# A hybrid block kernel on one core: unread TensorE products in the attention's maxima stretch and at the end of the first feed-forward

## The edit

Behind each of the first 54 score groups (all 40 of head 0, and 14 of head 1) TensorE computes one more group of four products with full 512 columns, into a bank of `ps_o` that nobody reads and that the first real product into it starts afresh. Behind the last group of chunk 0 there are eight such groups, and behind the last of chunk 1 four. This is done in both attentions. Each unread group uses operands of head 0 that are already loaded. At the feed-forward's end, after its last product, TensorE computes eight unread f32 products with 512 columns (`keep_warm`, one product recorded as two instructions) into a bank whose last reader has been waited for.

```diff
@@ mamba_out_ffn, tensor engine, behind the loop over chunks
                 last.then_inc(f2_ready, 1)
+            pe.wait_ge(o_read, NC)
+            keep_warm(pe, pso[:, :], g, act1[:, 0, :], 8)
@@ attention, tensor engine, item(h, n)
                 last.then_inc(q_ready, 1)
+                if NQ * h + n < NQ + LEAD:
+                    unread(8 if n + 1 == q_begins[1] and h == 0 else 4 if n + 1 == q_begins[2] and h == 0 else 1)
+
+            def unread(times):
+                for _ in range(times):
+                    for r in range(4):
+                        pe.matmul(ps_o[32 * r:32 * r + 32, 1, :], q_op[0][0:NR, part(0, r)], k_op[0][0:NR, 0:CH],
+                                  start=True, stop=True, skip_group_check=True)
```

## What the kernel has to compute

```python
# first block, at its end
r  = rmsnorm(y @ out_proj_w.T + x_norm) * norm_w
x += rmsnorm(gelu(r @ ffn_w1.T + b1) @ ffn_w2.T + b2 + r) * ffn_norm_w
# next step: mixture of experts on layernorm(x)
# attention (both of them), causal
q, k, v = heads(layernorm(x) @ Wq), heads(... @ Wk), heads(... @ Wv)
x += softmax(mask(scale * q @ k.T [+ bias])) @ v @ Wo
```

## The kernel as it stood

| what | value |
|---|---|
| time, median of 3 runs | 1951.91 us (1950.62 to 1955.39) |
| the profiled execution, its time / its span | 1949.34 / 1947.4 us |
| TensorE busy (matmul) | 1826.1 us, 94% |
| VectorE, ScalarE, GpSimd busy | 1566.8, 1213.3, 525.1 us |
| mean granted TensorE clock | 0.969 |
| granted clock, 500 to 505, 505 to 510, 510 to 540, 545 to 550 us (first attention) | 1.00, 0.72, 0.50, 1.00 |
| granted clock, 1455 to 1460, 1460 to 1490, 1490 to 1495, 1495 to 1500 us (second attention) | 0.61, 0.50, 0.63, 1.00 |
| granted clock, 290 to 295, 295 to 300, 300 to 305, 305 to 310 us (feed-forward's end, experts' start) | 1.00, 0.56, 0.50, 0.92 |
| TensorE's first score group of the interleaved part begins | 537.67 us and 1485.57 us |

### Its profile

How to read it: one execution, slowest core, us unless ns; L and a number is a source line. 1 busy time by engine, 2 the same in 40 slices (tenths; PEclk the granted TensorE clock), 3 DMA queues, 4 the chain that set the end, 5 groups by cost and what they waited for, 6 DMA issues and landing times. The chain is left out here.

```text
span 1947.4 us, 49261 instructions
## 1 busy us (share of the span) xinstructions
PE 1826.1 (94%) x19070; PEld 1005.3 (52%) x19070; DVE 1566.8 (80%) x3442; ACT 1213.3 (62%) x2417; POOL 525.1 (27%) x524
## 2 busy tenths in 40 slices
PE   6899987999799999999999988999979999999987
PEld 2555564444355555555444435555544555555554
DVE  6999965666889998996656569999668999999855
ACT  4798624122278887887422247987443888888855
POOL 0799920000200000004000006999430000000042
PEclk9999998999699999999999999999996999999999
DMA  5122200210312222222031111222021232232200
GB/s 169 65 98 87 87 1 15 82 51 28 115 26 52 52 52 51 52 40 42 1 83 49 44 45 56 98 97 88 1 75 55 50 56 56 56 56 56 32 23 23
DMA packets 58309, 110.18 MB, mean 57 GB/s; under 512 B 18935, under 2 KB 28676, under 8 KB 56668
## 3 DMA queue, kind: packets, MB, share of 16 engines
q1 hardware_dynamic: 57788, 106.51, 21.1%
q10 hardware_dynamic: 288, 0.52, 0.1%
HBM read 90.38 MB, written 16.22 MB: 55 GB/s over the span
## 5 line engine op out<-in xcount | busy, mean ns | idle before, releaser
L1831 ACT ACTIVATE a_probs<-a_ps_k 128x512 f32<-128x512 f32 (+3 forms) x1280 | 599.3, 544 | 216.4 <-PE a_ps_k L1730 135.1
L1712 PE MATMUL a_ps_q<-a_k_op,a_q_op 84*32 84x512 bf16 (+7 forms) x5120 | 537.7, 366 | 22.5 <-DVE a_maxes L1892 9.6
L1895 DVE TENSOR_REDUCE a_maxes<-a_ps_q 128x1 f32<-128x512 f32 x768 | 504.4, 686 | 66.4 <-PE a_ps_q L1712 63.7
L1726 PE MATMUL a_ps_k<-a_q_op,a_k_op 87*32 87x512 bf16 (+7 forms) x5120 | 514.9, 352 | 3.4 <-ACT a_probs L1831 2.7
L1748 PE MATMUL a_ps_o<-a_probs,a_vh 128*32 128x512 f32 (+3 forms) x2752 | 316.7, 505 | 0.8 <-ACT a_probs L1831 0.8
L1712 PEld LDWEIGHTS a_ps_q<-a_k_op,a_q_op 72*32 72x32 bf16 (+1 forms) x5120 | 188.2, 97 | 170.3 <-DVE a_maxes L1895 69.4
L1726 PEld LDWEIGHTS a_ps_k<-a_q_op,a_k_op 75*32 75x32 bf16 (+1 forms) x5120 | 185.2, 96 | 128.7 <-ACT a_probs L1831 76.9
L1892 DVE CUSTOM_DVE_ANT_0 a_ps_q<-a_ps_q,all_c_mask_q 128x128 f32<-128x128 f32 (+3 forms) x512 | 248.3, 496 | 4.1 <-PE a_ps_q L1712 3.0
L1153 ACT ACTIVATE e_silu<-e_psg,all_me_b 128x512 f32<-128x512 f32 x128 | 87.8, 687 | 228.8 <-PE e_psg L1085 228.8
L1236 DVE SCALAR_TENSOR_TENSOR e_mid<-e_psv,all_me_b,e_silu 128x512 f32<-128x512 f32 x128 | 95.7, 749 | 127.6 <-PE e_psv L1087 123.7
L1976 POOL CAST a_max_parts<-a_neg_max 128x16 bf16<-128x16 f32 x32 | 6.3, 198 | 705.9 <-DVE a_neg_max L1900 705.9
(11 more groups left out here) (304 smaller groups left out, 2899.7 us busy)
## 6 DMA issues: line engine op xcount, KB each, us to landing
e_w_rows<-e_comb SPq DMA_DIRECT2D x64, 256.0 KB, 3.2
a_q_op<-a_q_parts SPq DMA_DIRECT2D x30, 288.0 KB
a_k_op<-a_k_parts SPq DMA_DIRECT2D x30, 288.0 KB
m0st_c_rows<-m_c_rows SPq DMA_DIRECT2D x16, 512.0 KB
m0st_later<-m_c_rows SPq DMA_DIRECT2D x16, 512.0 KB
m1st_c_rows<-m_c_rows SPq DMA_DIRECT2D x16, 512.0 KB
m1st_later<-m_c_rows SPq DMA_DIRECT2D x16, 512.0 KB
a_outputs<-a_o_sb SPq DMA_DIRECT2D x448, 18.0 KB
```

Of the source, the lines that this page charges most:

```text
L1712: last = pe.matmul(ps_q[32 * r:32 * r + 32, use % QB, 0:width], q_op[h % SLOT][0:NR, part(t, r)], k_op[h % SLOT][0:NR, kc * CH:kc * CH + w ...
L1726: last = pe.matmul(ps_k[32 * r:32 * r + 32, b % KB, 0:width], k_op[h % SLOT][:, part(j, r)], q_op[h % SLOT][:, c * CH + first:c * CH + fir ...
L1831: act.activation(probs[:, n % PSLOT, 0:width], ps_k[:, b % KB, 0:width], ACT.Exp).then_inc(exp_done, 1)
L1895: dve.tensor_reduce(found, bank, AX.X, ALU.max).then_inc(q_read, 1)
```

## A guess before measuring

It took VectorE to bound the maxima stretch and half-clock TensorE the work just behind it. Gains of 3.0, 3.5 and 0.4 us in the attentions and 2.4 in the feed-forward made 9.3 us: 1942.6 us, between 1938.5 and 1948.5.

## Timing with the edit

About level: a run takes 0.44% more time than it did.

| | before | after |
|---|---|---|
| time, median of 19 runs each | 1952.46 us (1948.01 to 1956.62) | 1964.27 us (1945.82 to 1985.40) |
| ratio, 95% interval | | 1.0044 (1.0028 to 1.0061) |
| the profiled execution, time / span | 1949.34 / 1947.4 us | 1985.40 / 1983.5 us |
| mean granted TensorE clock, profiled execution | 0.969 | 0.963 |
| stretch of head 0's maxima (first score group to first `ps_k` product), first / second attention | 32.2 / 31.4 us | 46.2 / 45.9 us |

The kernel became slower, and its executions now spread over 39.6 us instead of 8.6. The ratio is taken without the four longest executions, the profiled one among them; here the spread is the change's own doing, so both are shown: with all 19 the median is 11.8 us, or 0.60%, above.

The account below looks back on a forecast made before the run.

Parts of the forecast that it names:

- the maxima stretch is bound by VectorE at 0.60 us a bank: Maxima stretch of both attentions: VectorE takes about 0.60 us per 512-column bank, TensorE 0.43 a group; maxima gain almost nothing.
- filling the short gaps would make the clock rise in the first chunks: Both attentions' maxima: unread groups leave slow TensorE no gap, so its clock rises from 0.50; two groups then take 0.43 us.
- the price of the low clock lies behind the stretch, and 3.0 and 3.5 us come back with the clock: Behind the maxima, TensorE bounds at half speed; full clock saves 3.0 us in the first attention, 3.5 in the second.
- the first banks of the chunks: Attentions: first banks of a chunk come about 0.2 us sooner, 0.4 us in all.
- the feed-forward's products give 2.4 us net: Feed-forward's end: eight products hold the clock; experts' transposes and first products shrink 2.6 us, 0.2 back for later block end.
- The way to the other side: Maxima stretches: clock falls in micro-gaps, some 30 banks per attention cost 0.26 us more, 16 in all; 1965 us; slower 0.07.

## Looking back

### Why the prediction was wrong

**The main cause.** The unread groups did not bring TensorE's clock back, and at half clock they cost more than VectorE's slack. In the profiled execution after the change the granted clock falls to 0.50 (1.2 GHz) 1.7 and 2.7 us into the maxima stretch of the two attentions and stays there to the stretch's end, with TensorE busy 4.9 to 5.0 of 5 us. A score group with its unread one then takes 0.85 us against VectorE's 0.60 a bank, and the stretch takes 46.2 and 45.9 us instead of 32.2 and 31.4. With all 128 rows of the array in use in each unread product, and nothing else changed but their operands, the clock was 1.00 throughout, the stretches took 31.1 and 30.9 us, and the kernel 1943.50 us, 0.45% less than before, where the change itself took 1964.27 us beside 1952.46. With 256 columns instead of 512 in each unread product the clock stayed at 0.50 too, and the stretches took 34.9 and 34.6 us.

**That the maxima stretch is bound by VectorE at 0.60 us a bank: right.** Where the clock was held, VectorE was busy 5.00 of 5 us with two groups of TensorE to each bank (second attention of an execution with the attention's part of the change alone, stretch 31.0 us).

**That filling the short gaps would make the clock rise in the first chunks: wrong, and the step that failed.** It took the gaps, seen beside a clock of 0.50 at 95% busy, for the reason of the low clock. With the gaps gone the clock, once fallen, stayed low as long as products of 72 or 84 rows and 32 columns were all that ran. In the first attention, before and after the change, it rose only some 7 us after the products of the interleaved part had begun, among them ones of 128 rows: from 537.67 us to about 544.7 before, and from 553.86 to about 560.6 after, behind some 44 us of work at half clock without a gap. In all eleven profiled attentions in which the clock stayed at 0.50 through the stretch, it rose 1.1 to 3.9 us behind the first product of probabilities with v (128 rows, f32, 32 columns), and in none ahead of it. With whole-array products as the unread ones, it fell at about 510 us and was back some 3 us later. The Trainium skill, "TensorE: Matmul & The Clock Gate", section "What's actually happening", has it that "the default state is throttled, and activity releases the throttle"; the trace here shows that being busy, by the profile's count, was not enough of it for some 44 us.

**That the price of the low clock lies behind the stretch, and 3.0 and 3.5 us come back with the clock: borne out in kind and about in size, where the clock is held.** With the 128-row products the first attention took 437.2 us from its first score group to the experts' first transposes, and the second, to its last score group, 389.3. Before it was 441.6 and 392.9, and in the execution with the feed-forward's products alone, whose attention is the same code, 438.7 and 395.5: one attention varies by some 3 us, but the sum of the two hardly does, 834.5 and 834.2 us, against 826.5. That is some 8 us, where 6.9 was forecast (3.0, 3.5, and 0.4 for the first banks of the chunks). The whole kernel came to 1943.50 us with these products, where 1942.6 was forecast for the change.

**That the feed-forward's products give 2.4 us net: borne out in some executions, not shown in the kernel's time.** Alone they measured 1.0002 (0.9989 to 1.0015). They held the clock over the block's end in all six profiled executions that have them (0.96 to 1.00 where it was 0.50, transposes 0.63 us instead of 1.09). In four of the six, the change's own and that of these products alone among them, it dipped to about 0.7 just behind, and the first product pair took 2.08 us in those two, as before (2.07). In the other two, with the 128-row products and with one unread group everywhere instead of eight and four behind chunks 0 and 1, it was 1.00 there too: the pair took 1.13 and 1.12 us, and the stretch from the feed-forward's last 32 products to the attention's first score group was 214.9 and 215.1 us, against 217.7 and 217.6 in the two executions without the feed-forward's products. Those 2.6 us or so are what was forecast; with the dip the stretch was 217.1 to 218.5 us, the longer ones with a first dip within those 32 products. What decides between the two stays open.

**The way to the other side: it named the cost, unread groups paid at half clock, but its time was met by luck.** It said 1965 us by a clock that falls back in short gaps, at 8 us for each attention, and gave all of "slower" 0.07. The median came to 1964.27 us, with the clock down though the gaps were gone. The price was too low: where the clock fell, the stretch took 14.0 and 14.5 us more. The 64 unread groups (52 single, 8 and 4) are 27 us of TensorE at 0.43, and only part fits into VectorE's slack, the more so as those behind narrow diagonal groups are 512 columns wide too. And the median execution, by its mean clock of 0.977, is likely one in which the clock fell in one attention and not in both: the attention's part alone in such an execution had 0.978 and 1958.87 us. About half the real price, taken for two attentions, and the real price, paid in one, come to nearly the same time.

**The spread was not foreseen.** Whether the clock falls while the first chunks' operands are awaited differs between executions: one execution of the attention's part alone had it at 0.50 in the first attention (stretch 45.7 us) and at 1.00 in the second (31.0 us), from the same code. The second attention took 20.0 us less there than where the clock had fallen. No, one or two such falls would give the three groups of executions seen: 1945.82 to 1953.30 us, 1956.16 to 1969.20 and 1974.83 to 1985.40, at mean clocks of 0.983 to 0.986, 0.973 to 0.981 and 0.963 to 0.966. Only one of these 19 has a trace, so the count of falls in the others is inferred from their mean clock and not shown. With one unread group in place of the eight and the four behind chunks 0 and 1 (ten fewer), all four executions took 1971 to 1980 us: the extra groups give the clock a chance, and are at most 1.6 us of a stretch's loss. What decides it in one execution stays open. So does whether the rows in use or the contents of the operands made the difference, as the identity replaced head 0's operands in both kernels that brought the clock back or held it. The products of probabilities with v, behind which it rose elsewhere, have 128 rows and no identity in them, but they are f32, so they don't settle it.

### What to carry to other kernels

Products put in only to keep TensorE's clock up should be of a shape that was seen, in a trace of the kernel at hand, to bring it back; here 32-column products of 72 or 84 rows did not in some 44 us, whole-array ones did in some 3. Keep their tiles like their neighbours' in columns, though, so that the weights need no swap (0.43 us for a pair of groups, 0.65 with the swap). And price them at half clock: if they don't fit under the bounding engine there, a fall of the clock turns a gain of some 4 us an attention into a loss of 13 to 18.

### What the runs showed of the hardware that was not expected

- Four 32-column products of 512 columns and one whole-array product of 512 columns take the same 0.43 us at half clock, and the profile calls TensorE busy 5.00 of 5 with either. Once it had fallen, the granted clock stayed at 0.50 for some 44 us with the first and was 1.00 again after some 3 us with the second.
- The clock held at 1.00 through the whole stretch with 84-row groups and 84-row unread ones too, in the one profiled attention in which it had not fallen ahead of them (second attention of the attention's part alone, TensorE busy 3.27 of 5 us at first and 4.3 to 5.0 after): the same work kept a clock that it did not bring back elsewhere.
- Next to a swap between 32-column and whole-array weights the next product started 0.32 to 0.33 us after the last at full clock, with a load of 0.10 us recorded at its start; between two sets of 32-column weights, of 72 and of 128 rows, the next group started 0.22 to 0.23 us after the last, with no such loss.
